# Splitting the row maxima of attention into three bfloat16 parts with five two-source instructions in place of six instructions

**Profiler page.** One profiled execution on the slowest core, in us unless ns is written; L12 is line 12 of the kernel. 1 busy time (PEld: TensorE's weight loads), 2 busy tenths in 40 slices (PEclk: granted clock), 3 DMA queues, 4 the chain that ended last, 5 costly groups with the idle time before them and its releaser, 6 DMA issues. The chain is left out here.

```text
span 965.4 us, 12164 instructions; the slowest of 8 cores (940.5 to 965.4 us)
## 1 busy us (share of the span) xinstructions
PE 811.2 (84%) x4707; PEld 548.8 (57%) x4707; DVE 441.5 (46%) x657; ACT 372.9 (39%) x692; POOL 379.1 (39%) x209
## 2 busy tenths in 40 slices
PE   4989999993899999999799868287647798989596
PEld 3868888882444444443489756155443565645485
DVE  1233333232767878571433112245417667721554
ACT  3221212220256565567454241144310465654561
POOL 3500000205346656457232243353327465665242
PEclk9999999996589999899999979558865699989698
DMA  7696654547703433430152044742029936200850
GB/s 198 193 239 195 211 152 124 153 133 222 167 4 97 100 100 100 100 109 2 31 158 86 0 146 150 190 102 71 23 80 258 238 95 150 88 1 2 209 151 22
DMA packets 83441, 117.04 MB, mean 121 GB/s; under 512 B 13488, under 2 KB 49840, under 8 KB 80304
## 3 DMA queue, kind: packets, MB, share of 16 engines
q1 hardware_dynamic: 83376, 116.18, 44.5%
HBM read 83.65 MB, written 32.51 MB: 120 GB/s over the span
## 5 line engine op out<-in xcount | busy, mean ns | idle before, releaser
L718 POOL TENSOR_TENSOR attn_pair<-attn_prob 128x768 f32<-128x768 f32 (+1 forms) x101 | 205.0, 2031 | 150.4 <-ACT attn_prob L866 150.3
L866 ACT ACTIVATE attn_prob<-attn_ps_t 128x384 f32<-128x384 f32 (+1 forms) x416 | 199.3, 530 | 144.6 <-PE attn_ps_t L766 122.1
L929 DVE TENSOR_REDUCE attn_mx<-sums 128x1 f32<-128x1024 f32 x160 | 191.5, 1220 | 105.0 <-PE sums L735 104.6
L735 PE MATMUL sums<-attn_k_st,attn_q_st 96*128 96x512 f32 x352 | 142.6, 509 | 56.3 <-DMA attn_k_st<-k_hi 50.1
L766 PE MATMUL attn_ps_t<-attn_q_st,attn_k_st 99*128 99x256 f32 (+1 forms) x576 | 157.3, 369 | 14.8 <-ACT attn_q_st L871 8.3
L766 PEld LDWEIGHTS attn_ps_t<-attn_q_st,attn_k_st 99*128 99x128 f32 x576 | 100.7, 206 | 105.4 <-ACT attn_prob L866 70.6
L735 PEld LDWEIGHTS sums<-attn_k_st,attn_q_st 96*128 96x128 f32 x352 | 71.8, 235 | 103.4 <-issue 50.6
L481 POOL TENSOR_TENSOR ctx_w_lo<-ctx_w_stage,ctx_w_hi 128x512 fp32r<-128x512 f32 x20 | 25.1, 1290 | 156.1 <-ACT ctx_w_hi L406 156.1
L704 POOL MEMSET attn_k_st<- 3x4096 f32 (+2 forms) x9 | 36.7, 4075 | 94.3 <-POOLq L56 93.9
L461 DVE SCALAR_TENSOR_TENSOR ctx_t_lo<-ctx_ps_y,ctx_b_col,ctx_t_hi 128x512 fp32r<-128x512 f32 (+1 forms) x36 | 26.5, 736 | 91.2 <-ACT ctx_t_hi L433 91.2
L433 ACT ACTIVATE ctx_t_hi<-ctx_ps_y,ctx_b_col 128x512 fp32r<-128x512 f32 (+1 forms) x36 | 24.4, 679 | 105.9 <-PE ctx_ps_y L391 82.7
(11 more groups left out here) (182 smaller groups left out, 1281.6 us busy)
## 6 DMA issues: line engine op xcount, KB each, us to landing
attn_k_st<-k_hi SPq DMA_DIRECT2D x64, 256.0 KB, 9.7
k_hi<-ctx_t_hi SPq DMA_DIRECT2D x32, 256.0 KB, 3.1
k_lo<-ctx_t_lo SPq DMA_DIRECT2D x32, 256.0 KB, 4.4
v<-ctx_v_out SPq DMA_DIRECT2D x8, 1024.0 KB, 6.4
attn_k_st<-k_lo SPq DMA_DIRECT2D x32, 256.0 KB, 9.3
feed<-in_L_xattn_W SPq DMA_DIRECT2D x16, 512.0 KB, 4.4
ctx_x<-in_ctx SPq DMA_DIRECT2D x4, 1024.0 KB, 10.0
attn_v_sb<-v SPq DMA_DIRECT2D x8, 512.0 KB, 4.0
```

The lines of the kernel that those rows point to most:

```text
L718: nc.gpsimd.tensor_tensor(pair[:, (u * PAIRS + p) % PAIR_SLOTS, :], prob[:, slot_of(u, 2 * p), :], prob[:, slot_of(u, 2 * p + 1), :], ALU. ...
L735: mm = nc.tensor.matmul(ps_s[:, at, j, :], q_st[0:3 * HD, slot, block * P:(block + 1) * P], k_st[0:3 * HD, slot, g, keys:keys + CH], start ...
L866: nc.scalar.activation(prob[:, slot_of(u, k), j * BANK:(j + 1) * BANK], ps_t[:, j, 0:BANK], ACT.Exp, scale=SCALE).then_inc(exp_done, 1)
L929: nc.vector.reduce_max(mx[:, u % 2, n:n + 1], tile, AX.X).then_inc(s_done, 1)
```

**Timings so far.**

| | us |
|---|---|
| median of three runs | 967.8 (963.89, 967.8, 1012.1) |
| span of the profiled execution, slowest core | 965.4 |
| spans of the eight cores in it | 940.5 to 965.4 |
| TensorE busy | 811.2 (84%) |
| VectorE busy | 441.5 (46%) |
| ScalarE busy | 372.9 (39%) |
| GpSimd busy | 379.1 (39%) |

**Task.**

```python
# layer 0: x attends to the context (2048 keys), then a GELU feed-forward
# layer 1: masked self-attention, cross-attention to the context, ReLU feed-forward, layer norms
def attend(q, k, v, mask=None):            # 16 heads of 32
    scores = einsum("bhqd,bhkd->bhqk", q, k) / sqrt(32)
    if mask is not None:
        scores = where(mask == 0, -1e9, scores)
    return einsum("bhqk,bhkd->bhqd", softmax(scores), v)

x = x + attend(x @ Wq + bq, ctx @ Wk + bk, ctx @ Wv + bv) @ Wo + bo
x = x + gelu(x @ W1 + b1) @ W2 + b2
x = layernorm(x + masked_self_attention(x))
x = layernorm(x + cross_attention(x, ctx))
x = layernorm(x + relu(x @ w1 + b1) @ w2 + b2)
```

**Patch.** The largest of the halves is now computed twice from the same inputs, once into float32 (`top`) and once rounded into bfloat16 (`parts[..., 0]`); the second remainder is likewise computed from its sources, once in float32 and once in bfloat16. The copies that rounded go, and with them two of the waits of the chain.

```diff
--- before.py
+++ after.py
@@ -589,7 +589,7 @@
         b_row = prob[:, PR - 1, 0:D]
         mx = core.sbuf("mx", [P, 2, QB * HALVES])
         top = core.sbuf("top", [P, QB])
-        rest = core.sbuf("rest", [P, 2, QB])
+        rest = core.sbuf("rest", [P, QB])
         parts = core.sbuf("parts", [P, QB, 3], BF16)
         o_odd = core.sbuf("o_odd", [P, queries]) if G == 2 else None
         d_odd = core.sbuf("d_odd", [P, queries]) if G == 2 else None
@@ -912,7 +912,7 @@
 
         @block.vector
         def _(dve):
-            CHAIN = 5
+            CHAIN = 4
 
             def tile_max(at, u, n):
                 dve.wait_ge(s_ready, u * NS + n + 1)
@@ -934,17 +934,13 @@
                 dve.wait_ge(s_done, (u + 1) * NS)
                 halves = mx[:, u % 2].rearrange("p (q h) -> p q h", h=HALVES)
                 nc.vector.tensor_tensor(top[:], halves[:, :, 0], halves[:, :, HALVES - 1], ALU.max).then_inc(top_chain, 1)
-                dve.wait_ge(top_chain, at + 1)
                 wait_from(dve, row_ready, u)
-                nc.vector.tensor_copy(parts[:, :, 0], top[:]).then_inc(top_chain, 1)
+                nc.vector.tensor_tensor(parts[:, :, 0], halves[:, :, 0], halves[:, :, HALVES - 1], ALU.max).then_inc(top_chain, 1)
                 dve.wait_ge(top_chain, at + 2)
-                nc.vector.tensor_tensor(rest[:, 0], top[:], parts[:, :, 0], ALU.subtract).then_inc(top_chain, 1)
-                dve.wait_ge(top_chain, at + 3)
-                nc.vector.tensor_copy(parts[:, :, 1], rest[:, 0]).then_inc(top_chain, 1)
+                nc.vector.tensor_tensor(rest[:], top[:], parts[:, :, 0], ALU.subtract).then_inc(top_chain, 1)
+                nc.vector.tensor_tensor(parts[:, :, 1], top[:], parts[:, :, 0], ALU.subtract).then_inc(top_chain, 1)
                 dve.wait_ge(top_chain, at + 4)
-                nc.vector.tensor_tensor(rest[:, 1], rest[:, 0], parts[:, :, 1], ALU.subtract).then_inc(top_chain, 1)
-                dve.wait_ge(top_chain, at + 5)
-                nc.vector.tensor_copy(parts[:, :, 2], rest[:, 1]).then_inc(parts_done, 1)
+                nc.vector.tensor_tensor(parts[:, :, 2], rest[:], parts[:, :, 1], ALU.subtract).then_inc(parts_done, 1)
 
             def outputs(u):
                 if G == 2:
```

**Effect.** Run time went down by 1.6%.

The changed kernel took 951.22 us (median of four runs, 948.44 to 951.48). Against the kernel before, the ratio is 0.9836, with a 95% interval of 0.9815 to 0.9857: 1.6% faster, about 16 us, where 4 us were forecast. Of the kernel before, 963.89 and 967.8 us enter the ratio: executions in which a die of the chip had a lower clock are left out of ratios with an interval, and on the chip of the first three experiments, where nearly every execution was so (0.86 against 0.89), the totals are set against the 979.23 us of the kernel before on that chip, without an interval.

What follows compares the result with a forecast made beforehand. TensorE was taken to bound the attention stages. A shorter chain (1.8 us) and fewer holds (some 2 us) made about 4 us, part of it returning as other waits: 964 us forecast, range 955 to 971.

Steps and rivals of the forecast that it cites:

- 4 us would leave the path: Split in the attention stages: shorter chain 1.8 us in five exposed turns, plus some 2 us from fewer holds.
- within 2%: Whole kernel: no change beyond 2% either way, chance 0.92; faster or slower by over 2%, 0.04 each.
- The undisturbed chain: Split's instructions with nothing in their way: 1.20 us to become 0.85, so 1.8 us less in five exposed turns.
- Two-source instructions are held as well: Split: a two-source instruction is not free of holds; the first subtraction took up to 1.70 us, median 0.17.
- The rival built on this: 13 turns inside the units: each gains one more exposed hold of 1.70 us, 22 us, 990 us; slower by over 2%, 0.04.
- The bound of 11.7 us: TensorE's wait for the split in five turns: all a free split could give back directly, 1.2% of the time.
- Some 2 us of the 11.7: Split instructions held beside GpSimd: fewer holds and a shorter window for them, not their end, some 2 us less.
- The part that was to return as waits on other tiles: After the split: VectorE reaches its next maximum before TensorE can feed it, so part of 4 us returns; no size.

Runs made afterwards that it cites:

- the first three experiments: Kernel before with two-source instructions for its copies, 968.54 us; kernel before with GpSimd's division two pair additions later, 970.44; changed kernel with two waits put back, 961.31.

**Why the prediction was wrong.**

The prediction said that the cost of the split (the instructions that cut the row maxima into three parts) was mostly hidden, that 4 us would leave the path, and 964 us. Measured: 951.22 us, a ratio of 0.9836 (0.9815 to 0.9857). The sign was right, and so was "within 2%", which had 0.92; the gain forecast was a quarter of the true one.

**The main cause.** VectorE's small instructions in the split wait for GpSimd, each until the GpSimd instruction under way has ended. In the kernel before, on eight cores, 202 of them, copies and two-source instructions alike, started at least 0.006 us behind a GpSimd instruction that had over 0.25 us to go; every one ended within 0.05 us of its end. With six dependent steps the chain ran from one GpSimd instruction into the next, and in the last two splits its sixth step met an addition of 2.34 us: 4.7 us for 1.2 us of work, and 3.0 to 3.1 us of idle TensorE. With three steps it is through in 1.6 to 1.8 us, ahead of that addition. Of the 16 us that were gained, 12.8 lie inside the attention stages. With GpSimd's division moved away from the split and the six instructions left as they were, 9.8 of these 12.8 us came back; with only the last two of the six joined, 10.8; with the changed kernel's five instructions put back into five dependent steps, 11.1. With six steps and only the copies replaced by two-source instructions, 6.8 came back: the third step started level with a GpSimd instruction in place of 0.01 us behind it, and the sixth missed the long addition. So the meetings set the time, and the number of steps is one way to change them. The Trainium skill, in "SBUF — State Buffer", section "SBUF: two separate sides", states that VectorE and GpSimd share one pair of ports as an exclusive lock, taken for a whole instruction by whichever starts first, and that VectorE asks for it in a two-port mode, or with two inputs in SBUF against a GpSimd instruction that reads SBUF. The traces agree: a VectorE instruction of 0.17 us took 1.70 beside an addition of 1.83, and one that started level with a GpSimd copy took 0.17.

**The undisturbed chain: right.** 1.20 us were to become 0.85; they became 0.74.

**Two-source instructions are held as well: right.** With the copies replaced by two-source instructions, in six steps, the hold in the first stage was 1.70 us, the copy's own figure. The rival built on this, one more hold in each of 13 turns and 990 us, did not come: the holds grew fewer with the steps.

**The bound of 11.7 us: wrong.** Once a split is done, TensorE turns the parts into rows. The prediction took TensorE's wait for the last part, in five of these turns, as all that a free split could give. But VectorE does the next reductions behind the split, and the turn waits for one of those too. In the last split but one, TensorE's 3.11 us stood under the reduction's name. By all releasers TensorE was idle, in the mean of the cores, 8.7 us ahead of the 13 turns inside the stages, and 9.4 us ahead of the first turn of each of the three stages; it is 1.4 and 6.9 now, so 9.8 us went.

**"Some 2 us of the 11.7" for the holds: mis-sized.** The prediction treated a shorter chain as a smaller chance of being held. But the long holds of the last two splits came on all eight cores alike, and with the shorter chain they did not become rarer, they went: 3.0 and 2.9 us of idle time (3.00 to none, 3.11 to 0.22). The part that was to return as waits on other tiles did not come: TensorE's idle time inside the stages fell by 9.3 us, more than the 7.3 that went ahead of the turns.

**The clock: left out.** The prediction had no term for it. TensorE's busy time in the last unit fell from 30.5 to 29.4 us with the same work, at a granted clock of 1.00 (2.4 GHz) in place of 0.96, and over the whole program from 805.2 to 800.0 in the mean of the cores. In the kernel before, where TensorE stood 3.1 and 3.0 us ahead of the last two turns, all eight cores fell to the lower level (1.2 GHz) at the first of these turns and seven again at the second, for 3.4 to 13.7 us in all. With GpSimd's division later, where TensorE stood ahead of the last turn alone, 1.8 us, seven of eight fell there. In the five profiles in which it stood no more than 0.9 us ahead of either, none of their 40 cores did. Inside the stages the cores spent 50 us at the lower level in place of 60.5. Of the time that the stages lost, 9.3 us are less idle time of TensorE and 3.6 less busy time, with the same work.

**What stays open.** The spans of the cores fell by 16.6 us in the mean (955.3 to 938.7), 12.8 of them between the first and the last copied row of maxima of the stages. Another 2.2 us lie behind the last copied row: from there to the last scores, 4.0 us at the lower clock level became none, and 31.9 us became 30.1. Ahead of and between the stages only 1.5 us went, though TensorE's idle time ahead of the first turns fell by 2.5; where the other 0.9 us went was not found out.

**What to carry to other kernels.**

Where small VectorE instructions on SBUF form a chain beside busy GpSimd work, count the dependent steps first and the nanoseconds after: each step can cost a whole GpSimd instruction. Look at which GpSimd instruction the last step meets; one step less, or GpSimd's work moved past the chain, may take away a hold ten times as long as the instruction. Where a step starts level with a GpSimd instruction, a few nanoseconds decide, and a count of steps is no forecast by itself. And price a late split by everything that stands behind it on its engine, under whatever name the waits appear.

**What the runs showed of the hardware.**

- An instruction with no semaphore of its own to wait for, issued right behind one that was held, mostly goes through the same gap. In the last split of the changed kernel the first subtraction took 0.58 us beside GpSimd's multiplication; the second started 0.07 us before that ended, took 0.16 and was through when GpSimd's next instruction had just begun. One split earlier, where GpSimd's next instruction started within 0.01 us of the second maximum, that maximum was held 0.77 us.
- A near tie decides: at a start 0.01 us behind GpSimd's copy the subtraction took 0.41 us, level with it 0.17, and from there the two chains ran 2.2 us apart.
- A reduction that reads PSUM ran its usual 1.22 us beside a GpSimd addition of 2.38 us.
